# Rotary attention rebuilt on four row strips with rotary halves apart, and the second causal mask of self-attention applied to the weights on GpSimd

### Which function is being tuned?

```python
q = (x @ wq.T + bq).reshape(Bx, Sx, H, DK).transpose(0, 2, 1, 3)
k = (x @ wk.T + bk).reshape(Bx, Sx, H, DK).transpose(0, 2, 1, 3)
v = (x @ wv.T + bv).reshape(Bx, Sx, H, DV).transpose(0, 2, 1, 3)
# rotate(x): x1 = x[..., ::2], x2 = x[..., 1::2]; stack([-x2, x1], -1).reshape
q, k = q * cos + rotate(q) * sin, k * cos + rotate(k) * sin
scores = einsum('bhqd,bhkd->bhqk', q, k); scores = where(causal, -inf, scores)
attn = softmax(scores / sqrt(DK), axis=-1)
out = einsum('bhqk,bhkd->bhqd', attn, v) ...
return out @ wo.T + bo
```

### What was edited?

In the rotary stage the rows of queries and keys are laid out so that a block of 128 partitions holds, for four heads, 32 even or 32 odd components each. The swapped projections go: one bank receives the even and the odd half, after a small bf16 product that writes the bias, VectorE multiplies both halves by cosine and sine in two instructions of 512 elements, and GpSimd adds the two with the halves of the sine product exchanged. The zero-padded keys go too: each score product takes 32 rows (one head's strip) and 128 columns, even and odd half one after the other, four strips into four banks. A whole sequence's 16 heads are scored in one go, so the maxima and exponentials of a sequence follow behind, and the next scores wait for all four units' exponentials. Value bias goes through the output projection ahead of the stage into one row bias. The loops are unrolled. In the self-attention the mask product of the second, turned scores goes, and GpSimd sets the masked weights to zero after the exponential (`keep_past`); the weighing waits for that.

```diff
 # self-attention
+            def keep_past(n, j):
+                pool.wait_ge(exp_done, 8 * n + j + 1)
+                seen = expT[:, j % 4, :].rearrange("p (h q) -> p h q", h=G)
+                pool.affine_select(out=seen, in_=seen, compare_op=ALU.is_ge, fill=0.0, base=0,
+                                   pattern=[[0, G], [1, S]], channel_multiplier=-1).then_inc(kept, 1)
...
-                mask_product(scoreB[j % 2], n, j // 4, True)
+                if masked:
+                    mask_product(scoreB[j % 2], n, j // 4, True)
...
-                pe.wait_ge(exp_done, 8 * n + j + 1)
+                pe.wait_ge(kept if own else exp_done, 8 * n + j + 1)
...
 # rotary attention, TensorE
-                        for bk, w in ((qb, "wqT"), (kb, "wkT")):
-                            turned_x = [hT[:, q, i, :] for i in range(2)]
-                            split_product(pe, bk[:, 0:W2], [v[w][:, i, k, :] for i in range(2)], turned_x)
-                            mm = split_product(pe, bk[:, W2:2 * W2], [v[w + "_swapped"][:, i, k, :] for i in range(2)], turned_x)
+            def project(n, u):
...
+                if i:
+                    pe.wait_ge(mixed, 2 * i)
+                w, of = v["wqT" if u % 2 == 0 else "wkT"], [hT[:, n % 2, k, :] for k in range(2)]
+                for half in range(2):
+                    out, j = projb[:, half * W2:(half + 1) * W2], u // 2 * 2 + half
+                    pe.matmul(out, v["qk_bias"][:, 8 * (u % 2) + j, :], v["ones_bf"][:], start=True, stop=False)
+                    mm = split_product(pe, out, [w[:, k, j, :] for k in range(2)], of, start=False)
+                mm.then_inc(projected, 1)
...
-                        for i in range(2):
-                            j = 2 * g + i
-                            mm = pe.matmul(out[:, i * W2:(i + 1) * W2], qT[:, p, j, b * S:(b + 1) * S],
-                                           kz[:, p, j, b, :, :].rearrange("p h t -> p (h t)"), start=False, stop=(i == 1))
+                for out in scoreb:
+                    pe.matmul(out[:].rearrange("p (h k) -> p h k", h=NG), identb[:],
+                              v["causal"][:].unsqueeze(1).to_broadcast([P, NG, S]), start=True, stop=False)
+                at = slice(b * S, (b + 1) * S)
+                for g in range(NG):
+                    for half in range(2):
+                        for strip in range(STRIPS):
+                            rows = slice(32 * strip, 32 * strip + 32)
+                            mm = pe.matmul(scoreb[strip][:, g * S:(g + 1) * S], qk[rows, n % 2, 0, g, half, at],
+                                           qk[rows, n % 2, 1, g, half, at], start=False, stop=(g == NG - 1 and half == 1))
...
 # rotary attention, VectorE and GpSimd
+                        for k, table in enumerate(("rope_cos", "rope_sin")):
+                            dve.tensor_tensor(turns[:, i % 2, k].rearrange("p h (b t) -> p h b t", b=2), of,
+                                              v[table][:].unsqueeze(2).to_broadcast([P, 2, 2, S]), ALU.mult).then_inc(mixed, 1)
...
+                        pool.tensor_tensor(qk[:, n % 2, u % 2, u // 2], turns[:, i % 2, 0], turns[:, i % 2, 1, ::-1, :],
+                                           ALU.add).then_inc(rotated, 1)
```

More of the change, by code:

```diff
@@ L450, in split_max @@
                 pool.tensor_tensor(parts[2], mrest[:], parts[1], ALU.subtract).then_inc(mpart_ready, 1)
-            for t in range(STEPS):
[L453 to L487, removed]
@@ new lines, in keep_past @@
+            def keep_past(n, j):
[3 more added lines that the diff above has]
+                                   pattern=[[0, G], [1, S]], channel_multiplier=-1).then_inc(kept, 1)
+            for t in range(STEPS):
+                for u in range(8):
+                    e, j = second(t, u)
+                    if own and has(e):
+                        keep_past(e, j)
+                    if u == 0 and has(t - 4):
+                        split_max(t - 4, 1)
+                    if u == 2 and kind != "cross0" and has(t):
+                        pool.wait_ge(ln_done, 2 * (t + 1))
+                        bias = v["L0_attn_bf" if own else "L1_xattn_bv"][:].unsqueeze(1).to_broadcast([P, 2, D])
+                        xs = v["x"][:, 2 * t:2 * t + 2, :]
+                        if own:
+                            placed = xn[:, t % 2, :, :].rearrange("p b (d h) -> p b h d", h=H)
+                            heads = xs.rearrange("p b (h d) -> p b h d", h=H)
+                            pool.tensor_tensor(heads, heads, placed, ALU.add).then_inc(x_mid, 1)
+                            pool.wait_ge(x_mid, t + 1)
+                        pool.tensor_tensor(xs, xs, bias, ALU.add).then_inc(x_pre, 1)
+                    if u == 4 and has(t - 3):
+                        split_max(t - 3, 0)
+                    if u == 5 and has(t):
+                        part_of = lambda k: part[:, t % 2, :, k, :]
+                        left = rest[:].rearrange("p (s t) -> p s t", s=2)
+                        pool.wait_ge(part1, t + 1)
+                        if t:
+                            pool.wait_ge(part3, t)
+                        pool.tensor_tensor(left, qk[:, t % 2, :, :], part_of(0), ALU.subtract).then_inc(pool_split, 1)
+                        pool.wait_ge(pool_split, 2 * t + 1)
+                        pool.tensor_scalar(part_of(1), left, 1.0, 0.0, ALU.mult, ALU.add).then_inc(pool_split, 1)
+                    if u == 6 and has(t):
+                        pool.wait_ge(pool_split, 2 * t + 2)
+                        pool.tensor_tensor(part_of(2), left, part_of(1), ALU.subtract).then_inc(part3, 1)
+                        if t < LANES:
+                            clear_keys(t)
+                        if t == LANES - 1:
+                            set_tables()
+                    n = t - 2
+                    if u == 7 and masked and has(n):
+                        flat = lambda tile: tile.rearrange("p s b k -> p (s b k)")
+                        pool.wait_ge(mask_high, n + 1)
+                        pool.tensor_tensor(flat(mask[:, n % LANES, 1]), mraw[:, n % 2].rearrange("p s t -> p (s t)"),
+                                           flat(mask[:, n % LANES, 0].bitcast(F32)), ALU.subtract).then_inc(mask_split, 1)
@@ L700, in scores @@
                 b, g = j // 4, j % 4
+                alone = kind == "cross1" or (own and ready is b_ready)
                 for i in range(G):
@@ L989, in _ @@
                     act.copy(v[split[i]][:, 0, :, :], whole[:, i, :, :]).then_inc(highs, 1)
-            act.wait_ge(queries_loaded, 16 * len(queries))
-            for name in queries:
-                act.activation(v[name][:], v[name][:], ACT.Copy, scale=HD1 ** -0.5)
+            act.wait_ge(biases_loaded, 16 * 2)
+            act.activation(bias[0:J1, 0, :], bias[0:J1, 0, :], ACT.Copy, scale=HD1 ** -0.5).then_inc(bias_scaled, 1)
             act.wait_ge(turned, 1)
@@ L1033, in _ @@
             mm.then_inc(turned, 1)
+            pe.wait_ge(value_loaded, 16 * 2)
+            pe.wait_ge(copied, 2)
+            for j in range(J1):
+                mm = pe.matmul(bias_bank[0:1, S:2 * S], value_bias[:, j:j + 1], v["woT"][:, j, :], start=(j == 0), stop=(j == J1 - 1))
+            mm.then_inc(turned, 1)
+            pe.wait_ge(row_copied, 1)
+            pe.wait_ge(bias_zero, 2)
+            pe.matmul(bank[:, 0:D], wide_ones[:], row_bias[:], start=True, stop=True).then_inc(turned, 1)
 def ffn_phase(nc, a, v):
@@ L1158, in rotary_attention @@
+        vals = sb("vals", [P, 3, 2, H * HD1])
+        negmax = sb("negmax", [P, 8, NG])
+        probs = sb("probs", [P, RING, NG * S])
+        sums, inv = sb("sums", [P, RING, NG]), sb("inv", [P, RING, NG])
+        pT = sb("pT", [P, 2, NG * S])
         oT = sb("oT", [P, 2, J1, S])
         stats = sb("stats", [P, 6])
-        qb, kb = bank("q"), bank("k")
-        scoreb, turnb = [bank("score0"), bank("score1")], [bank("turn0"), bank("turn1")]
-        outb, mixb = bank("out"), bank("mix")
+        projb, turnb, outb, mixb = bank("proj"), bank("turn"), bank("out"), bank("mix")
@@ L1163, in rotary_attention @@
+        scoreb = [bank(f"score{i}") for i in range(STRIPS)]
         ln = {k: sem(k) for k in ["var_ready", "root_ready", "chain"]}
[L1164 to L1169, removed]
@@ new lines, in rotary_attention @@
+        v_psum, v_ready, max_done, exp_done = sem("v_psum"), sem("v_ready"), sem("max_done"), sem("exp_done")
+        a_ready = several("a_ready", STRIPS)
+        inv_done, normed, turned, pT_ready, pv_done, o_ready, y_ready, upd = (
+            sem("inv_done"), sem("normed"), sem("turned"), sem("pT_ready"), sem("pv_done"),
+            sem("o_ready"), sem("y_ready"), sem("upd"))
+        STEPS = NP + 3
+        has = lambda n: 0 <= n < NP
+        unit = lambda t, u, lag: 8 * (t - 2) + u - lag
@@ new lines, in rotary_attention @@
+        exists = lambda un: 0 <= un < 8 * NP
```

(170 more changed lines are left out.)

335 lines of the change are left out of this document (105 added, 230 removed).

### What does the profiler show before the change?

How to read it: one execution, slowest core, us unless ns; L and a number is a source line. 1 busy time by engine, 2 the same in 40 slices (tenths; PEclk the granted TensorE clock), 3 DMA queues, 4 the chain that set the end, 5 groups by cost and what they waited for, 6 DMA issues and landing times. The chain is left out here.

```text
span 1947.5 us, 44516 instructions
## 1 busy us (share of the span) xinstructions
PE 1595.1 (82%) x15468; PEld 1269.0 (65%) x15468; DVE 1160.1 (60%) x2717; ACT 908.4 (47%) x2675; POOL 753.3 (39%) x1108
## 2 busy tenths in 40 slices
PE   1899998759999980095899999999999568874998
PEld 0576666636666650095788788888887456654998
DVE  5444543633444438965766766767776457666677
ACT  1455544624444430152466656556656546653332
POOL 3633320053233206423555555555555465523000
PEclk9999999869999995598999999999999779995999
DMA  4322220043323205300000000000000045420000
GB/s 108 101 84 84 75 76 12 6 117 86 101 82 98 86 3 179 108 1 1 1 1 2 0 0 0 0 0 0 0 0 1 25 132 141 133 71 1 12 16 16
DMA packets 80636, 95.52 MB, mean 49 GB/s; under 512 B 12030, under 2 KB 71646, under 8 KB 75112
## 3 DMA queue, kind: packets, MB, share of 16 engines
q1 hardware_dynamic: 79048, 88.58, 16.0%
q10 hardware_dynamic: 1440, 4.98, 0.7%
HBM read 71.07 MB, written 21.00 MB: 47 GB/s over the span
## 5 line engine op out<-in xcount | busy, mean ns | idle before, releaser
L641 DVE TENSOR_REDUCE cross_negmax<-cross_scoreA 128x4 f32<-128x512 f32 x256 | 175.9, 689 | 240.9 <-PE cross_scoreA L703 238.9
L1202 POOL TENSOR_TENSOR rot_kz<-rot_cosp,rot_sinp 64x256 f32<-64x256 f32 x256 | 195.7, 764 | 256.4 <-DVE rot_sinp L1295 246.8
L538 ACT ACTIVATE cross_expT<-cross_scoreB 128x512 f32<-128x512 f32 x256 | 151.8, 598 | 177.7 <-PE cross_scoreB L703 177.1
L1243 ACT ACTIVATE rot_probs<-rot_score,rot_negmax 128x128 f32<-128x128 f32 x512 | 181.3, 368 | 52.0 <-DVE rot_negmax L1303 51.6
L641 DVE TENSOR_REDUCE self_negmax<-self_scoreA 128x4 f32<-128x512 f32 x128 | 87.3, 684 | 140.4 <-PE self_scoreA L703 140.4
L1235 ACT COPY rot_pT<-rot_turn 128x512 f32<-128x512 f32 x128 | 75.2, 588 | 184.2 <-PE rot_turn L1380 182.7
L1212 POOL TENSOR_TENSOR rot_probs<-rot_probs,rot_inv 128x512 f32<-128x512 f32 x128 | 133.2, 1041 | 28.5 <-DVE rot_inv L1318 17.6
L1295 DVE SCALAR_TENSOR_TENSOR rot_cosp<-rot_q,v_L_attn_bq,v_rope_cos 128x256 f32<-128x256 f32 x128 | 61.8, 483 | 134.5 <-PE rot_k L898 130.8
L1371 PE MATMUL rot_score<-rot_kz,rot_qT 128*128 128x256 f32 x512 | 132.3, 381 | 0.0
L703 PE MATMUL cross_scoreA<-cross_ks,cross_qs 125*128 125x128 bf16 x1024 | 104.1, 226 | 21.7 <-DMA cross_ks<-mask_scratch 20.5
L703 PEld LDWEIGHTS cross_scoreA<-cross_ks,cross_qs 125*128 125x128 bf16 x1024 | 66.6, 101 | 67.6 <-issue 47.5
(11 more groups left out here) (313 smaller groups left out, 4677.6 us busy)
## 6 DMA issues: line engine op xcount, KB each, us to landing
stack_scratch<-cross_part SPq DMA_DIRECT2D x32, 384.0 KB, 5.0
cross_qs<-stack_scratch SPq DMA_DIRECT2D x64, 192.0 KB
cross_ks<-stack_scratch SPq DMA_DIRECT2D x64, 192.0 KB
stack_scratch<-self_part SPq DMA_DIRECT2D x16, 384.0 KB, 4.6
self_qs<-stack_scratch SPq DMA_DIRECT2D x32, 192.0 KB
self_ks<-stack_scratch SPq DMA_DIRECT2D x32, 192.0 KB
bf_w_up<-in_L_ffn_up_weights SPq DMA_DIRECT2D x9, 512.0 KB, 4.0
bf_w_down<-in_L_ffn_down_weights ACTq DMA_DIRECT2D x9, 512.0 KB, 4.2
```

The source lines that it names most:

```text
L538: act.activation(expT[:, j % 4, :], scoreB[j % 2][:], ACT.Exp).then_inc(exp_done, 1)
L641: dve.tensor_reduce(to, scoreA[u % 2][:].rearrange("p (h k) -> p h k", h=G), AX.X, ALU.max, negate=True).then_inc(max_done, 1)
L1202: pool.tensor_tensor(kz[r, q, k, :, i, :], cosp[r, k % 2, 1, :].rearrange("p (b t) -> p b t", b=2), sinp[r, k % 2, 1, :].rearrange("p (b t ...
L1243: act.activation(probs[:, k % 4, i * S:(i + 1) * S], scoreb[k % 2][:, i * S:(i + 1) * S], ACT.Exp, bias=negmax[:, k % 4, i:i + 1], accum_o ...
```

### What were the times without the change?

| | |
|---|---|
| median of 3 runs | 1955.13 us (1953.45 to 1956.78) |
| the profiled execution: its time | 1949.28 us |
| its span | 1947.5 us |
| TensorE busy | 1595.1 us, 82% |
| TensorE weight load busy | 1269.0 us, 65% |
| VectorE busy | 1160.1 us, 60% |
| ScalarE busy | 908.4 us, 47% |
| GpSimd busy | 753.3 us, 39% |
| mean granted TensorE clock | 0.931 |

### What did the forecast say?

The prediction took TensorE to bound the rotary stage and the self-attention. It summed 1955 - 61 (projection) - 28 (scores) - 20 (self-attention) + 10 (new waits) = 1856 us, 8 times in 10 between 1805 and 1925 us.

### Did it help?

The kernel now needs 26.5% more time.

| | before | changed |
|---|---|---|
| median | 1954.74 us (4 runs) | 2473.37 us (4 runs, 2470.41 to 2475.73) |
| ratio, 95% interval | | 1.2651 [1.2629, 1.2673] |
| span of the profiled execution | 1947.5 us | 2468.5 us |
| TensorE busy | 1595.1 us, 82% | 1689.8 us, 68% |
| VectorE, ScalarE, GpSimd busy | 1160.1, 908.4, 753.3 us | 1035.1, 867.6, 787.7 us |

A forecast was written before the change was run, and what follows sets the result against it.

The forecast's parts named there:

- TensorE bounds both stages: Rotary stage and self-attention: TensorE is the bound, busy 194.6 of 200 us and 147.3 of 160 us; other engines have room.
- Eight products instead of twelve save 61 us: Rotary projection on TensorE: four of twelve 256-column products go, removing 0.47 us in each of 128 slots, 61 us.
- Strip products save 28 us: Rotary scores: sixteen 32-row instructions at 0.040 us replace four, 0.64 us a unit instead of 0.86, 28 us over 128 units.
- Self-attention gains 20 us: Self-attention: 128 mask products go, 29 us; GpSimd's masking now stands between exponential and weighing, so 20 us is counted.
- The weights stage ahead changes little: Weights stage ahead of the rotary stage: little change claimed, with no term in the sum.
- New waits in the rotary stage cost 10 us: Rotary stage: 10 us given back for new waits, on the one projection bank and on exponentials before the next scores.
- The two waits that I named: Rotary stage: one projection bank written and read in turn; scores waiting for the previous sequence's exponentials; 10 us allowed together.
- The strongest way to the other side: Rotary scores: strips' weight loads don't overlap, 1.72 us a unit, scores grow 110 us, about 1994 us; slower by over 0.2%: 0.11.

### Why was the prediction wrong?

The main cause: the change reordered TensorE's rotary slot so that the turn of the weights comes directly behind the preceding projection, while GpSimd divides those weights only after it has added the rotated halves of that projection. Projection, two VectorE products, GpSimd's addition and division, turn and weighing then run one after the other. One such slot took 7.73 us: projection 1.9, VectorE 1.3, GpSimd 2.3, turn 1.05, weighing 1.05. On average over a step of eight slots, some of which also hold scores or an output projection, it was 9.4 us (75.1 us from the scoring of one pair's first sequence to that of the next pair), against 4.75 us before. Over the stage TensorE stood idle 294.8 us before the turn for GpSimd's division, where the kernel before shows 1.5 us. Putting GpSimd's division ahead of its addition, and nothing else, brought the changed kernel from 2473.4 to 2084.4 us. Moving TensorE's projection ahead of the turn instead brought it to 2111.3 us (one run). And the kernel before, with turn and weighing moved ahead of the projection and nothing else of the change, took 2443.95 us (one run) instead of 1953.85, with 288.9 us of idle time before the turn.

Step by step:

- TensorE bounds both stages. True of the kernel before, 194.6 of 200 us in the rotary stage. It was carried over to the kernel after without asking what would bound that one. There TensorE was busy 122.8 of 200 us.
- Eight products instead of twelve save 61 us. Right: 0.95 us a slot instead of 1.42, so 60 us of TensorE's work over 128 slots.
- Strip products save 28 us. Right in mechanism, sized too small: 0.031 us each at the full clock, not 0.040, so 0.50 us a unit of four heads instead of 0.86 and 46 us over 128 units. The Trainium skill (TensorEngine Tiling (Array Packing), Key Properties) says that different tiles can load weights and multiply in parallel. The trace agrees: 64 loads of 128 columns, drawn at 0.18 us or more each, and 64 products fit into 2.00 us.
- Self-attention gains 20 us, 29 us of mask products less some waiting for GpSimd. Right, a little large: done alone in the kernel before it gained 14.7 us (ratio 0.9925 [0.9907, 0.9943]).
- The weights stage ahead changes little. Small, but not nothing: the rotary stage began at 885.2 us in the changed kernel and at 892.8 us with the self-attention part alone, so 7.6 us were gained, 2 of them already in the self-attention.
- New waits in the rotary stage cost 10 us. This is the step that failed. With the measured sizes of the other terms the sum would be 1955 - 60 - 46 - 15 = 1834 us; the kernel took 639 us more than that. The two waits that I named cost little: TensorE stood idle 9.0 us in the whole stage for the projection bank, and none of its idle time is put down to the exponentials ahead of the next scores. The waits that I did not name cost 294.8 us before the turn and 124.0 us before the weighing. I did not follow the new order of instructions: what stands right ahead of each wait on its own engine, and what the engine it waits for must finish first.
- The strongest way to the other side was weight loads that don't overlap, 1994 us. The kernel did end on that side, but by another way; the loads overlapped.

The second cause is of the same kind. ScalarE's copy that empties the output bank, of which the kernel before has only one too, stood behind up to two units of exponentials, and TensorE's weighing waited up to 2.7 us for it in the changed kernel and up to 4.2 us with the division first. With the division first, moving that copy to the start of its slot brought 2084.4 down to 1965.8 us. Without the exchange on GpSimd the same move brought 2473.4 to 2319.4 us (one run).

The clock adds to both. The granted clock was 0.99 in the stage before and 0.71 after, changing between the levels of 2.4 and 1.2 GHz: 64 strip products take 2.00 us where it was 1.00 and 3.15 us where it was 0.61 (1337.75 to 1340.90), and it was 0.50 from 1311.4 to 1321.1 us, after TensorE had stood still for 3.1 us before the turn at 1306.6 and 2.7 us before the weighing at 1310.4. An estimate from busy times: before, TensorE was busy 596.5 us of the 636 us around the stage. With 106 us of work less it should be 490.5, it was 702.7 of 1155. So idle time grew by some 413 us, the lower clock added some 212, and 106 were saved, which makes the 519 us by which this stretch is longer. The lower clock is taken for a consequence of the idle time, since each edit that took idle time away raised it, from 0.72 to 0.87 in a window of 200 us with the division first, and to 0.91 over the stage with the copy first as well; no run held the clock fixed.

What the change meant to save was there the whole time. With the division and ScalarE's copy both moved, TensorE is busy 526.5 us in the stage, 70 less than before even at 0.91 of the clock, and yet the kernel takes 1965.8 us, 27 more than the kernel before with the self-attention part alone (1939.1) and 132 more than the 1834 us of the sum above. So the two orders are not all that the 10 us left out. In this kernel's stage TensorE is idle 146 us of 672, where it was 40 of 636 before; among the waits that remain are, in a stretch of 400 us, 44 us for the output bank and 17 for the rotated keys. Whether a further order would turn the 70 us into time was not tried.

### What carries over to other kernels?

When a change reorders an engine's instructions or a slot, list for each wait what stands ahead of the awaited instruction on its own engine, and follow that back until it leaves the slot or closes; a closed lap gives the slot's length as a sum, however idle the engines are. A busy bound says what a stage may gain, and the lap says what it will take. Such a lap is seen in the waits as engines that each wait for the next in a circle while none is near full, and is cut by placing instructions whose inputs are old ahead of those whose inputs are new.

### What did the runs show of the hardware that I had not expected?

Products of 32 rows on four strips, in fp32 with a weight load of 128 columns each, start every 0.031 us at the full clock, where half of a 256-column product over all rows takes 0.107 us: 3.4 times the rate for equal columns. The Trainium skill (TensorE: Matmul & The Clock Gate, Measured speedup vs the span model) has 3.07 times for four row tiles with 512 columns; the trace shows somewhat more with 128.

A few microseconds of idle time in each slot cost about half as much again through the clock (212 beside 413 us by the estimate above): the stage ran at 0.71, and the eight products of a projection took 1.71 us at the low level (1311.46 to 1313.17) where they took 0.95 us at the full one.
